# A clip's 31 full frames loaded by one DMA over 31 partitions instead of two over 16 and 15

**Trace summary.** The page is one execution under the profiler, slowest core; times in us unless marked ns, Lnnn a source line. Parts: engine busy times, 40 slices in busy tenths (PEclk is TensorE's granted clock), DMA queues, the critical chain, the costliest instruction groups (busy, mean ns, idle before and its releaser), DMA issues. The chain is left out here.

```text
span 1490.2 us, 31827 instructions
## 1 busy us (share of the span) xinstructions
PE 1330.2 (89%) x12062; PEld 1087.3 (73%) x12063; DVE 756.2 (51%) x1695; ACT 477.8 (32%) x821; POOL 436.8 (29%) x638
## 2 busy tenths in 40 slices
PE   3899798989898989898999998998999846999997
PEld 3677676767686878777777777787877735788776
DVE  5346262626262736354545445363734366665654
ACT  3442424242424243333424242424243341111111
POOL 3112222222222221213122231222222034566554
PEclk9799999999999999999999999999999977999999
DMA  9130303030303031312304040403012343444443
GB/s 208 40 49 23 57 22 57 20 59 19 58 21 56 28 49 38 39 49 28 66 11 77 7 70 12 65 25 52 31 18 50 115 142 94 158 149 151 154 146 104
DMA packets 52144, 97.50 MB, mean 65 GB/s; under 512 B 13886, under 2 KB 14270, under 8 KB 52106
## 3 DMA queue, kind: packets, MB, share of 16 engines
q1 hardware_dynamic: 34290, 60.18, 20.1%
q0 software_dynamic: 13712, 35.86, 7.7%
q10 hardware_dynamic: 4104, 0.93, 0.5%
HBM read 49.96 MB, written 35.82 MB: 58 GB/s over the span
## 5 line engine op out<-in xcount | busy, mean ns | idle before, releaser
L1182 PE MATMUL qk_out<-frames_t_high,wqk_high 128*128 128x512 f32 (+1 forms) x640 | 254.6, 398 | 1.4 <-DVE wqk_low L845 1.4
L1182 PE MATMUL qk_out<-frames_t_high,wqk_low 128*128 128x512 f32 (+1 forms) x640 | 252.7, 395 | 0.0
L1182 PE MATMUL qk_out<-frames_t_low,wqk_high 128*128 128x512 f32 (+1 forms) x640 | 252.0, 394 | 0.0
L1182 PE MATMUL row_out<-w_ffn_halves,z_t_high 128*128 x568 | 184.5, 406 | 5.0 <-issue 1.6
L924 DVE TENSOR_REDUCE score_max<-scores 128x8 f32<-128x256 f32 x64 | 26.6, 416 | 265.2 <-PE scores L1299 265.2
L1182 PEld LDWEIGHTS qk_out<-frames_t_high,wqk_low 128*128 128x128 f32 (+1 forms) x640 | 117.2, 183 | 32.0
L1182 PEld LDWEIGHTS qk_out<-frames_t_high,wqk_high 128*128 128x128 f32 (+1 forms) x640 | 117.1, 183 | 32.0 <-DVE wqk_low L845 1.8
L1182 PEld LDWEIGHTS qk_out<-frames_t_low,wqk_high 128*128 128x128 f32 (+1 forms) x640 | 117.5, 184 | 31.1
L516 POOL TENSOR_TENSOR prob<-prob,prob_scale 128x256 f32<-128x256 f32 x64 | 39.5, 617 | 336.6 <-DVE prob_scale L936 336.6
L1299 PE MATMUL scores<-k_features,q_features 128*32 128x32 f32 x4096 | 54.4, 211 | 85.0 <-issue 79.3
L1182 PEld LDWEIGHTS row_out<-w_ffn_halves,z_t_high 128*128 128x128 f32 x568 | 103.4, 190 | 29.2 <-issue 9.8
(11 more groups left out here) (210 smaller groups left out, 2696.4 us busy)
## 6 DMA issues: line engine op xcount, KB each, us to landing
h_rows<-h SPq DMA_DIRECT2D x64, 257.5 KB, 2.6
samples<-in_x SPq DMA_DIRECT2D x64, 128.0 KB
w_ffn_halves<-in_L_ffn_W SPq DMA_DIRECT2D x8, 1024.0 KB, 7.1
samples<-in_x SPq DMA_DIRECT2D x64, 120.0 KB
q_features<-v SPq DMA_DIRECT2D x66, 96.0 KB
k_features<-v SPq DMA_DIRECT2D x66, 96.0 KB
gathered<-h_rows,index_now POOLq DMA_INDIRECT x71, 3.4
out<-result,index_now POOLq DMA_INDIRECT x71, 2.9
```

The lines of the kernel that those rows point to most:

```text
L1182: last = pe.matmul(out_ap, w, m, start=start and n == 1, stop=stop and n == 3 * len(pairs), skip_group_check=not (start and stop))
```

**Starting point.**

- median of three runs: 1497.99 us (1493.21 to 1504.2)
- profiled execution: 1492.04 us, its span 1490.2 us
- TensorE (PE) busy: 1330.2 us, 89% of the span
- VectorE (DVE) busy: 756.2 us, 51%
- ScalarE (ACT) busy: 477.8 us, 32%
- GpSimd (POOL) busy: 436.8 us, 29%
- hardware DMA queue q1: 34290 packets, 60.18 MB, 20.1% of 16 engines' span
- mean granted clock of TensorE: 0.946 of full speed

**Task.**

```python
frames = pad(x).reshape(256, 32, 512)
h = einsum('bfh,kh->bfk', frames, D)              # D: DCT basis, 512x512
h = h + attention(layernorm(h), ...)              # 8 heads, plus 4 points of 3 coordinates per head
y = layernorm(h)
k = sum(y[..., 0, None] > BINS, -1)               # 0..7
return h + y @ W[k]                               # W: 8 x 512 x 512
```

**Change tried.** Each clip's 31 full frames are loaded by one transfer over partitions 32c to 32c + 30 in place of one over the first 16 and one over the next 15. A block's samples take five transfers rather than nine (four clips and the tails), and `XD`, the semaphore count that VectorE waits for, follows. The same bytes go to the same places. A second, identical definition of `expert_low` goes too.

```diff
-        XD = 9 * 16
+        XD = 5 * 16
...
                 for c in range(CLIPS):
                     full = src[c, :, 0:(FRAMES - 1) * HOP].rearrange("t (f n) -> f t n", n=HOP)
-                    for at, end in ((0, 16), (16, FRAMES - 1)):
-                        sp.dma_start(xs[32 * c + at:32 * c + end, :, :], full[at:end, :, :])\
-                            .then_inc(x_loaded, 16)
+                    sp.dma_start(xs[32 * c:32 * c + FRAMES - 1, :, :], full).then_inc(x_loaded, 16)
```

More of the change, by code:

```diff
@@ L1016, in expert_low @@
                                   ALU.subtract).then_inc(we_low, 1)
[L1018 to L1022, removed]
             def body(i, nxt, first, second):
```

**Predicted.** In the loop it took TensorE as 89% busy and the sample loads as far off the critical path; only the start would lose time. Sum: 1498 + 32 = 1530 us, 8 times in 10 between 1506 and 1575.

**Outcome.** Change in run time: +1.9%.

With one transfer per clip the kernel takes 1523.8 us, the median of four runs (1519.61 to 1530.86), against 1497.33 us before, now the median of four: a ratio of 1.0186, 95% interval 1.0153 to 1.0219. It is about 27 us slower. The profiled execution took 1519.61 us, with a span of 1517.8.

A forecast was written before the change was run, and what follows sets the result against it.

The forecast's parts named there:

- The spread: Sample loads: 31 rows cannot be shared evenly among several engines, so each transfer likeliest runs on one DMA engine.
- The rate of that engine: Sample loads: one engine moves 22 GB/s, so a block's 1.02 MB needs about 45 us.
- The rival of 9 GB/s per engine: Sample loads: one engine keeps only 9 GB/s, about 114 us each against a block's 66, ending near 2200 us; a tenth.
- The loop costs nothing: Block loop: a load of about 45 us still fits into the 60 us before its samples are read.
- The way the start is lost: Kernel start: dct_sum, wq and wk stand behind the first samples on that one engine, delaying everything behind, block 1's load included.
- The forecast 52 us for the samples: Kernel start: the first samples, sent at 3 us, land near 52 us instead of before 23.75.
- The sum: Whole kernel: 1498 us plus 32 us for the delayed start gives 1530 us.

**Why the prediction was right.**

**Main cause.** A sample transfer over 31 partitions runs on one DMA engine at about 25 GB/s, so the first block's 1.02 MB take some 41 us, where 143 GB/s, the rate of a sample load before, gives 7. While they are issued they also hold SyncE's queue, with dct_sum, wq and wk behind them. At the kernel's start there is too little other work to cover that: TensorE ran out of it at 31 us and took up wq at 64.8 instead of 28.9, and block 1 was centred 35.75 us later. With block 0's load alone put back to 16 and 15 rows, the kernel took 1496.2 us (ratio 0.9982); with block 0's load alone changed, it took 1536.8 us (ratio 1.0274). With 30 rows per transfer and the 31st frame in one of its own, six transfers instead of five, it took 1500.3 us (ratio 1.0019, interval 0.999 to 1.0049).

**The spread, right.** The forecast that 31 rows go through one engine rested on no row of the profile before. The DMA share after is 0.07 (one engine of sixteen, always busy, is 0.0625); with 30 rows it is 0.95 (fifteen of sixteen are 0.94).

The Trainium skill, "DMA: Bandwidth & Descriptors", section "Why a DMA increments its semaphore by 16 and not by 1", states that the number of engines is the largest k up to 16 that divides the slowest dimension of both sides, which makes 1 for 31 and 15 for 30. The traces agree, with shares of 0.07 and 0.95.

**The rate of that engine, near enough.** Forecast were 22 GB/s and 45 us, from the weights' 359 GB/s on sixteen engines; measured were 24 to 26 GB/s, 40.7 us of held queue in the loop, and samples still moving 45 us after the issue. The rival of 9 GB/s per engine, which would have given some 2200 us, took the rate of sixteen engines that share transfers of 16 and 15 partitions (143 GB/s together) and did not come: one engine alone is nearly three times as fast as each of those. Its sum set 66 us for a block, where a block took 71 (995.7 us for 14). That the sixteen collide, as the forecast supposed, was not isolated.

**The loop costs nothing, right.** The last load was issued at 1042.86 us, the queue was free at 1083.75, and the samples were read at 1101.63 without a wait. Fifteen loads on one engine, with block 0's as before, gave 1496.2 us, though VectorE waited 4.2 us for the first of the fifteen.

**The way the start is lost, incomplete.** The forecast let dct_sum and the weights queue up behind the samples on the engine. In fact they were not even issued: SyncE's queue was held for 40 us by the five sample transfers (nine took about 5 us in all before), and dct_sum went out at 43.08. Taking that away alone did not help, though: with dct_sum, wq and wk issued ahead of the samples TensorE had wq at 33.9, and the kernel still took 1527.6 us, since the samples landed at 63.0 us and VectorE centres them before it scales wq. That order delays the samples too (they had landed by 56.7 in the changed kernel), so what their landing costs by itself is not shown. The forecast 52 us for the samples is not seen in the changed kernel, where dct_sum landed last, at 56.7.

**The sum, right in total, by errors that offset each other.** Forecast +32, measured +26.5 (and +32 when timed again).

- The start cost 36 us rather than 32. The forecast had the samples landing at 52, though its own 3 + 45 makes 48 and it gives no source for the rest, and then 8 us for the weights, wk near 60. In fact dct_sum, wq and wk were issued from 43.08 on, 9 us before that 52, and wk took 20.3 us from issue to landing. So TensorE started 35.95 us later than before.
- That TensorE, idle from 31 us on, had fallen to half its clock (granted clock 0.50, 1.2 GHz) cost little more. The first pass over wq and wk took 6.99 us instead of 4.13, and the product after it began 38.80 us later than before; but at the centring of block 1 it was 35.75 again. The kernel before had a granted clock of 0.50 in this part too, from 33 to 42 us.
- Against the 36 us, the stretch between the centrings of blocks 1 and 15 was 9.4 us shorter than before, which the forecast did not have; timed again it was 3.9 us shorter.

Kernels with a late start show that last term best. With later loads of 16 and 15 rows the stretch took 1002.8 and 1002.1 us in two profiles; with later loads that trickle it took 986.3 and 991.8, and 994.2 with the weights issued ahead. TensorE's unexplained idle time in the scores was 70 us in the first two and 54 to 58 in the other three. With an early start the same was at most slight: 998.7 us and 65.6 idle with trickling loads, against 995.7 before and 1001.1 with 30 rows per transfer, both 69.8 idle. So the later loads, when they trickle, seem to help a kernel that started late, by 8 to 16 us. What TensorE waits for there, and how the loads bear on it, was not isolated and stays open. It is not the cause of the measured outcome, but it seems to be why the total is below that of the kernel in which only block 0's load is whole (1524 and 1530 us against 1537 and 1540). Without it the forecast would have been too low by 7 to 10 us.

**What to carry to other kernels.**

Before joining or cutting a transfer, look at the row count of its partition dimension: 16 + 15 rows, or 30 + 1, kept nearly all DMA engines at work here, and 31 only one. A slow load that is prefetched a block ahead can hide such a mistake nearly entirely; look for its price at the start, where the first load has nothing to hide behind and everything issued after it on the same queue waits too.

**What the runs showed of the hardware.**

- One engine of sixteen moved rows of 2 KB at 24 to 26 GB/s, while transfers over 16 and 15 partitions, with a DMA share of 0.98, reached only 143 GB/s together (9 per engine), and transfers over 30 partitions, on fifteen engines, 190 GB/s (12.7 each). So an engine's rate beside the others says little of its rate alone.
- Issuing is not free of the transfer: four transfers of 124 rows each, all on one engine, held SyncE's queue for about 28 us, and the small one behind them held it for another 12; four of 120 rows on fifteen engines were issued in 1.95 us.
